# Every other block of a kernel's second reading loaded from ScalarE's DMA queue

## The chip, the cores and the metric

The kernel runs on one core of a Trainium2 chip. The metric is the device time of one execution in microseconds (us); the median of three runs of the kernel before is 816.93 us (816.64 to 818.3).

## What is computed

One layer of a graph network on 8192 nodes with 64 features, all in float32:

```python
h = jnp.maximum(_layernorm(x, axis=-1), 0.0)
A = adj.at[idx, idx].add(1.0)                     # adj is 8192 x 8192
d = jax.lax.rsqrt(A.sum(axis=1))
out = (d[:, None] * A * d[None, :]) @ (h @ W + b)
out = (out - out.mean(0)) * jax.lax.rsqrt(out.var(0) + 1e-5) * gamma + beta
x = x + jax.nn.leaky_relu(out, negative_slope=0.01)
```

The scale d of a column is known only when the whole row of that number has been summed. The matrix is 268 MB and does not fit on the chip, so a part of it is read twice: once for the row sums, and a second time for the product.

## The kernel before

**Blocks.** The matrix is cut into 16 x 16 blocks of 512 x 512 numbers, 1 MB each, named (g, c) by row and column; the host lays out a transposed copy, `adjt`, in which each block is contiguous. On the chip there are 25 slots of one block (`pool_t`). In the second reading 20 of them are in use by blocks; two hold x, and three were given over to the results and other data.

**The steps.** `make_steps` writes the list of all loads by hand, 315 of them. The first reading (`"tile"` and `"far"` steps, 259 loads) goes through the rows and sums each; blocks whose column scale is already known, or soon will be, stay in their slots and are multiplied there. The second reading (`"again"` steps, lines 112 to 121) holds the 54 blocks whose column scale was not known in time. It is numbered t = 0 to 55: t = 2 and 3 are the two halves of x (`"xt"`, 1 MB each), the other 54 are blocks in the order of rows 2, 3, ... 10, 0, 1. The last one, t = 55, block (1, 15), is split into two halves of 512 KB, each with a semaphore of its own, so that its product can start on the first half.

**The plan.** `make_plan` gives each load its slot, with the load that held the slot before (`ld["before"]`), and fixes the order in which TensorE (PE) takes the products, `pe_order`. Its times serve that order alone; at run time all waits are by semaphores. The products of the second reading are taken in the order of the loads.

**SyncE (SP)** issues all loads in the order of the list (lines 438 to 453). Before each it waits until the load that held the slot is done with: for a block of the second reading, that is the product of the earlier block (`used`, line 427).

**PE** runs `product` (lines 490 to 521): it waits for the block's semaphore and issues 16 matmuls. When a row of the output is finished, PE also runs a pair of small pieces for it, `spread_d` (line 545) and `other_half` (line 554), at places fixed in `make_chains`. These need ScalarE and VectorE (DVE) between them.

**ScalarE (ACT)** issues two small loads of constants at the start (lines 605 and 606), works through the steps of the first reading, takes the degree of row 15 (line 633, in the step t = 0 of the second reading, after PE's `degree` of that row, line 536), and then has only 16 copies to make, one for each row of the output:

```python
for f in range(G):
    act.wait_ge(d_mm, f + 1)
    if f >= 2:
        act.wait_ge(z_scaled, f - 1)
    nc.scalar.activation(dcol[f % 2], dps[:, 0:HALF], ACT.Copy).then_inc(d_ready, 1)
```

**The end.** After the last product come the statistics of the last row (lines 730 to 758), the activation (line 645), the sum with x (line 765) and six stores (line 456).

Of the kernel before, what the change touches and what calls it, by code (L numbers as in the profile page):

```python
# [9 lines left out]
G = N // TS  # L10
# [52 lines left out]
def row_order(g):  # L63


    lower, far = list(range(g)), far_pieces(g)
    lead, far = far[:2], far[2:]
    n = len(lower) + len(far)
    at = {-(-(i + 1) * n // g) - 1: c for i, c in enumerate(lower)}
    order = lead + [at[t] if t in at else far.pop(0) for t in range(n)]  # L70
    if g >= 2:
        order.remove(0)
        order.insert(order.index(1), 0)
    order += [g] + list(range(g + 1, g + BAND[g] + 1))
    if g == G - 1:
        order[-2:] = [g, g - 1]
    return order


def make_steps():  # L80

    steps = []

    def new_step(kind, g, c, t):
        ld = dict(n=len(steps), kind=kind, g=g, c=c, summed=None, far=None, product=None, split=None)
        steps.append(dict(n=len(steps), kind=kind, g=g, c=c, t=t, load=ld, block=0, deg=None, closes_row=False))
        return steps[-1]

    adds = fars = 0
    for g in range(G):  # L90
        order = row_order(g)
        blocks = sum(not isinstance(c, tuple) for c in order)
        nth = 0
        for t, c in enumerate(order):
            if isinstance(c, tuple):
                step = new_step("far", g, None, t)
                fars += 1
                step["load"]["piece"], step["load"]["far"] = c, fars
            else:
                step = new_step("tile", g, c, t)  # L100
                nth += 1
                step["block"] = nth
                adds += 1 if nth == 1 else 2
                step["load"]["summed"] = adds
                if nth == blocks:
                    step["load"]["split"] = g
                step["folds"] = nth == blocks - 1
                step["closes_row"] = nth == blocks
            if t == 0 and g >= 1:
                step["deg"] = g - 1  # L110
            step["fars"] = fars
    again = [(g, c) for g in AGAIN_ROWS for c in range(g + BAND[g] + 1, G)]
    again[XT_AT:XT_AT] = [None, None]
    half = 0
    for t, gc in enumerate(again):
        step = new_step("again" if gc else "xt", *(gc or (None, None)), t)
        if gc is None:
            step["load"]["half"] = half
            half += 1
        if t == 0:  # L120
            step["deg"] = G - 1
    steps[-1]["load"]["split"] = G
    return steps


# [183 lines left out]
def layer_kernel(nc, xn_dram, xt, adj, adjt, consts, out):  # L309
    fp32 = mybir.dt.float32  # L310
    ACT, ALU, AX = mybir.ActivationFunctionType, mybir.AluOpType, mybir.AxisListType
    steps = make_steps()
    products, pe_order, reserved = make_plan(steps)
    z_slots = reserved[1:]
    chains, finals, pe_program = make_chains(products, pe_order)
    loads = [s["load"] for s in steps]
# [8 lines left out]
    with ExitStack() as ctx:  # L325
# [3 lines left out]
        def sem(name):  # L329
            return ctx.enter_context(nc.semaphore(name))  # L330
# [38 lines left out]
        def z_chunks(t, n):  # L369
            return pool_t[:, z_slots[t // RB][0], t % RB:t % RB + n]  # L370
# [11 lines left out]
        slot_in = [sem(f"slot_in{s}") for s in range(SLOTS)]  # L382
        split_in = sem("split_in")
        x_in, const_in = sem("x_in"), sem("const_in")
        summed = sem("summed")
# [14 lines left out]
        def tile(ld):  # L400
            return pool_t[:, ld["slot"]]

        def piece(ld):
            k, parts, col, width, at = ld["piece"]
            return tile(ld).rearrange("p r k -> p (r k)")[:, 0:parts * width].rearrange("p (r k) -> p r k", r=parts)
# [12 lines left out]
        def wait_slot(eng, before):  # L418

            if before["summed"] is not None:  # L420
                eng.wait_ge(summed, before["summed"])
            if before["split"] is not None:
                eng.wait_ge(deg_mm, before["split"] + 1)
            if before["far"] is not None:
                eng.wait_ge(far_done, before["far"])
            if before["product"] is not None:
                eng.wait_ge(used, before["product"]["m"] + 1)
# [7 lines left out]
        @block.sync  # L435
        def _(sp):
            sp.dma_start(xn, xn_dram).then_inc(x_in, 16)
            for ld in loads:
                before = ld["before"]
                if before is not None:  # L440
                    wait_slot(sp, before)
                elif ld["slot"] in X_SLOTS or ld["slot"] == SCRATCH_SLOT:
                    sp.wait_ge(x_ready, CH)
                if ld["kind"] == "far":
                    sp.dma_start(piece(ld), piece_of(adj, ld)).then_inc(slot_in[ld["slot"]], 16)
                elif ld["kind"] == "xt":
                    sp.dma_start(tile(ld), xt[ld["half"]]).then_inc(slot_in[ld["slot"]], 16)
                elif ld["split"] is not None:
                    src = adjt[ld["g"], ld["c"]]
                    sp.dma_start(tile(ld)[:, 0:2], src[:, 0:2]).then_inc(slot_in[ld["slot"]], 16)  # L450
                    sp.dma_start(tile(ld)[:, 2:4], src[:, 2:4]).then_inc(split_in, 16)
                else:
                    sp.dma_start(tile(ld), adjt[ld["g"], ld["c"]]).then_inc(slot_in[ld["slot"]], 16)
            for e, (t, n) in enumerate(TAIL):
                sp.wait_ge(out_ready, e + 1)
                sp.dma_start(out[:, TS * t:TS * (t + n)], z_chunks(t, n)).then_inc(out_st, 16)
            sp.wait_ge(out_st, 16 * len(TAIL))
# [145 lines left out]
        @block.scalar  # L603
        def _(act):
            act.dma_start(cst[:], consts[:, 0:P + F + 2]).then_inc(const_in, 16)
            act.dma_start(scratch[:, 3, 0:P + F], consts[:, P + F + 2:2 * (P + F + 1)]).then_inc(const_in, 16)
            act.wait_ge(const_in, 32)
            for step in steps:
                t = prologue(step["n"], 0)
                if t is not None:  # L610
                    act.wait_ge(xc_ready, t + 1)
                    nc.scalar.activation(sq, xc, ACT.Square).then_inc(sq_ready, 1)
                t = prologue(step["n"], 3)
                if t is not None:
                    act.wait_ge(ht_tp, t + 1)
                    if t >= 1:
                        act.wait_ge(x_mm, t)
                    nc.scalar.activation(h_t.rearrange("p (q i) -> p i q", i=RB),  # L618
                                         h_tp[:].rearrange("p (i q) -> p i q", i=RB), ACT.Copy).then_inc(ht_ready, 1)
                if step["kind"] == "far":  # L620
                    ld, g = step["load"], step["g"]
                    wait_load(act, ld)
                    if g >= 2:
                        act.wait_ge(far_summed, g - 1)
                    k, parts, col, width, at = ld["piece"]
                    for r in range(parts):
                        last = nc.scalar.activation(piece(ld)[:, r], piece(ld)[:, r], ACT.Copy,  # L627
                                                    accum_out=farpart[:, g % 2, k + r, at:at + 1])
                    last.then_inc(far_done, 1)
                g = step["deg"]  # L630
                if g is not None and not far_pieces(g):
                    act.wait_ge(deg_mm, g + 1)
                    nc.scalar.activation(deg[:, g % 2], dps[:, 0:RB], ACT.Identity, bias=ones[:, 0:1]).then_inc(deg_ready, 1)  # L633
                if (step["g"], step["t"]) == EVAC_AT:
                    wait_slot(act, reserved[0][1])
                    act.wait_ge(used, first_main_end + 1)
                    nc.scalar.activation(zsave[:], acc[0][:], ACT.Copy).then_inc(saved, 1)
            for f in range(G):
                act.wait_ge(d_mm, f + 1)
                if f >= 2:  # L640
                    act.wait_ge(z_scaled, f - 1)
                nc.scalar.activation(dcol[f % 2], dps[:, 0:HALF], ACT.Copy).then_inc(d_ready, 1)  # L642
            act.wait_ge(ab_ready, 1)
            for t, n in TAIL:
                nc.scalar.activation(z_chunks(t, n), z_chunks(t, n), ACT.Prelu, bias=fin[:, 1:2], scale=fin[:, 0:1],
                                     alpha=SLOPE).then_inc(affine, 1)
# [144 lines left out]
```

## Time and profile before

| | us |
|---|---|
| median of 3 runs | 816.93 |
| profiled execution | 817.73 |
| its span, first to last instruction | 815.9 |
| PE busy in matmuls | 604.1 (74%) |
| VectorE busy | 527.1 (65%) |
| ScalarE busy | 135.5 (17%) |
| packets of SP's DMA queue, share of the 16 DMA engines' time | 98.7% |
| bytes moved, mean rate | 332.31 MB, 407 GB/s |

The profile shows one execution. "Busy" of an engine leaves out its waits and the time in which it issues DMAs. The DMA lines give how much of the time the core's 16 DMA engines had a packet in hand, and the bytes that they moved. A transfer is "landed" when its last engine has signalled it. In lists of instructions an engine's name with a q (SPq, ACTq) is its sequencer, which issues DMAs; the bracket at the end of a line is the time in which the engine stood idle before it, and what ended that.

### The profile page before, as it was taken

The page shows a single profiled execution, that of the slowest core. Times are in us where ns is not written, and L with a number is a line of the kernel's source. Part 1 is how long each engine was busy: PE and PEld are TensorE (multiplying, and loading weights), DVE is VectorE, ACT ScalarE, POOL GpSimd, SP SyncE. Part 2 cuts the span into 40 slices and gives each one's busy share as a digit, 9 for nine tenths or more (in the row PEclk, how much of TensorE's full clock was granted, in tenths as well). Part 3 has the DMA queues.
Part 4 walks back from the last instruction along what each step waited for, and adds up shares of the span by engine and source line. Part 5 has one row for each costly group of instructions (what it writes and reads, how often), then busy time and mean ns, then how long its engine had stood idle before and what let it go on. Part 6 is the DMA issues. An engine that isn't in the chain of part 4 may idle for free.

```text
span 815.9 us, 11697 instructions
## 1 busy us (share of the span) xinstructions
PE 604.1 (74%) x4836; PEld 467.6 (57%) x4836; DVE 527.1 (65%) x552; ACT 135.5 (17%) x181; POOL 65.6 (8%) x62
## 2 busy tenths in 40 slices
PE   0344556465656769797778896979898989999893
PEld 0233344253545657585657585858676666788661
DVE  1783874446465869898979889899999950100213
ACT  3704934342322020101010000000000000000102
POOL 0122010000000000100000101010100011111300
PEclk9999566868695959797969696989897989999997
DMA  9999999999999999999999999999999999999994
GB/s 370 422 419 420 421 420 420 422 418 420 403 423 414 420 412 415 412 417 415 419 391 422 371 415 367 414 415 408 420 420 421 418 419 421 420 419 422 420 419 164
DMA packets 50564, 332.31 MB, mean 407 GB/s; under 512 B 5456, under 2 KB 5712, under 8 KB 14416
## 3 DMA queue, kind: packets, MB, share of 16 engines
q1 hardware_dynamic: 50224, 331.37, 98.7%
q8 instruction: 39, 0.64, 0.3%
q10 hardware_dynamic: 288, 0.20, 0.1%
q14 instruction: 13, 0.11, 0.0%
HBM read 329.45 MB, written 2.10 MB: 406 GB/s over the span
## 4 chain that ended last, share of the span: by engine, by line
issue 32%; PE 25%; DVE 24%; DMA 14%; POOL 3%; ACT 1%; DVEq 0%; ACTq 0%; POOLq 0%; SPq 0%
PE acc L518 23%; DVE racc L670 19%; DMA tiles<-adjt_dram 13%; POOL tiles L467 2%; DMA tiles<-consts_dram 1%; PE dps L536 1%; POOL dinv L471 1%; DVE rs L682 1%; PE dps L545 1%; POOL y L475 1%; DVE tiles L710 1%; DVE tiles L701 1%; DVE tiles L703 0%; DVE rs L677 0%; PE acc L563 0%
## 5 line engine op out<-in xcount | busy, mean ns | idle before, releaser
L518 PE MATMUL acc<-tiles,y 128*64 128x256 f32 x4096 | 491.7, 400 | 40.9 <-POOL y L475 20.6
L670 DVE TENSOR_TENSOR racc<-racc,tiles 128x1024 f32<-128x1024 f32 x340 | 418.0, 1229 | 58.2 <-DMA tiles<-adjt_dram 37.5
L518 PEld LDWEIGHTS acc<-tiles,y 128*64 128x64 f32 x4096 | 356.3, 145 | 156.8 <-issue 49.5
L627 ACT ACTIVATE tiles<-tiles 128x2048 f32<-128x2048 f32 (+3 forms) x68 | 105.5, 1553 | 246.2 <-DMA tiles<-adj_dram 246.2
L530 PE MATMUL dps<-cst,tiles 128*128 128x1 f32 x256 | 49.9, 325 | 74.7 <-DMA tiles<-adjt_dram 74.7
L530 PEld LDWEIGHTS dps<-cst,tiles 128*128 128x128 f32 x256 | 48.8, 293 | 81.4 <-DMA tiles<-adjt_dram 81.4
L730 DVE TENSOR_TENSOR tiles<-acc,rs 128x256 f32<-128x256 f32 x16 | 6.7, 417 | 111.7 <-PE acc L518 111.7
L471 POOL TENSOR_TENSOR dinv<-deg,power 128x4 f32<-128x4 f32 x16 | 20.7, 1296 | 546.7 <-DVE deg L691 352.0
L536 PE MATMUL dps<-cst,rs 128*128 128x1 f32 x128 | 29.8, 354 | 26.5 <-DVE rs L682 26.5
L665 DVE TENSOR_TENSOR racc<-tiles 128x1024 f32<-128x1024 f32 x16 | 19.6, 1227 | 40.2 <-DMA tiles<-adjt_dram 39.6
L536 PEld LDWEIGHTS dps<-cst,rs 128*128 128x128 f32 x128 | 28.5, 328 | 27.7 <-DVE rs L682 27.7
L633 ACT ACTIVATE deg<-dps,cst 128x4 f32<-128x4 f32 x5 | 1.3, 263 | 246.4 <-PE dps L536 246.4
L572 PE MATMUL acc<-tiles 128*128 128x128 f32 x64 | 14.0, 387 | 23.6 <-ACT tiles L618 23.6
L563 PE MATMUL acc<-cst,tiles 128*128 128x128 f32 x32 | 8.4, 413 | 30.5 <-DVE tiles L716 30.5
L642 ACT ACTIVATE rs<-dps 128x256 f32<-128x256 f32 x16 | 6.1, 384 | 129.6 <-PE dps L545 122.8
L572 PEld LDWEIGHTS acc<-tiles 128*128 128x128 f32 x64 | 11.9, 277 | 26.8 <-ACT tiles L618 25.8
L563 PEld LDWEIGHTS acc<-cst,tiles 128*128 128x128 f32 x32 | 5.5, 207 | 32.3 <-issue 19.5
L481 POOL TENSOR_TENSOR racc<-cst,dinv 128x512 f32<-128x512 f32 x16 | 16.6, 1039 | 84.8 <-PE dps L545 84.8
L682 DVE TENSOR_TENSOR rs<-rs,tiles 128x512 f32<-128x512 f32 x32 | 22.1, 692 | 1.1
L467 POOL TENSOR_TENSOR tiles<-tiles,power 128x8 f32<-128x8 f32 x8 | 14.9, 1868 | 70.9 <-DVE tiles L711 70.9
L691 DVE SCALAR_TENSOR_TENSOR deg<-dps,farsum 128x4 f32<-128x4 f32 x11 | 1.8, 162 | 23.0 <-PE dps L536 23.0
L701 DVE TENSOR_REDUCE tiles<-tiles 128x8 f32<-128x512 f32 x8 | 5.5, 682 | 14.3 <-DMA tiles<-consts_dram 11.9
(41 smaller groups left out, 150.2 us busy)
## 6 DMA issues: line engine op xcount, KB each, us to landing
tiles<-adjt_dram SPq DMA_DIRECT2D x239, 1024.0 KB, 15.5
tiles<-adj_dram SPq DMA_DIRECT2D x45, 1024.0 KB, 17.7
tiles<-adjt_dram SPq DMA_DIRECT2D x34, 512.0 KB, 16.0
tiles<-adj_dram SPq DMA_DIRECT2D x12, 768.0 KB, 15.1
tiles<-xn_dram SPq DMA_DIRECT2D x1, 2048.0 KB, 8.1
tiles<-xt_dram SPq DMA_DIRECT2D x2, 1024.0 KB, 17.6
out_dram<-tiles SPq DMA_DIRECT2D x4, 256.0 KB, 2.6
out_dram<-tiles SPq DMA_DIRECT2D x2, 512.0 KB, 2.7
```

Source lines behind the costliest of these rows:

```text
L467: nc.gpsimd.tensor_tensor(rstd, var, power[:], ALU.pow).then_inc(rstd_ready, 1)
L471: nc.gpsimd.tensor_tensor(dinv[:, g], deg[:, g % 2], power[:, 0:RB], ALU.pow).then_inc(dinv_ready, 1)
L481: nc.gpsimd.tensor_tensor(spread[f % 2].rearrange("p (k i) -> p k i", i=P), ident.unsqueeze(1).to_broadcast([P, RB, P]), dinv[:, ch["g"]]. ...
L518: mm = nc.tensor.matmul(row[F * h:F * (h + 1), :], y[:, RB * u["c"] + k, :], tile(ld)[:, k, HALF * h:HALF * (h + 1)], start=opens and k == ...
L530: nc.tensor.matmul(dps[:, r:r + 1], tile(ld)[:, k, P * r:P * (r + 1)], ones[:, 0:1], start=k == 0 and r == 0, stop=False)
L536: mm = nc.tensor.matmul(dps[:, r:r + 1], rs[:, P * r:P * (r + 1)], ones[:, 0:1], start=False, stop=r == RB - 1)
L563: mm = nc.tensor.transpose(h_tp[:, P * r:P * (r + 1)], xc[:, 2 * r:2 * r + 2, :].rearrange("p b f -> p (b f)"), ident)
L572: mm = nc.tensor.matmul(h_mm[:, P * r:P * (r + 1)], h_t[:, P * r:P * (r + 1)], w2, start=True, stop=True)
L627: last = nc.scalar.activation(piece(ld)[:, r], piece(ld)[:, r], ACT.Copy, accum_out=farpart[:, g % 2, k + r, at:at + 1])
L665: nc.vector.tensor_tensor(racc[:], tile(ld)[:, 0:2], tile(ld)[:, 2:4], ALU.add).then_inc(summed, 1)
L670: nc.vector.tensor_tensor(racc[:], racc[:], tile(ld)[:, 2 * a:2 * a + 2], ALU.add).then_inc(summed, 1)
L682: nc.vector.tensor_tensor(rs[:], rs[:], tile(ld)[:, k], ALU.add).then_inc(summed, 1)
```

## The change

Every "again" load with an odd t, but for the last one, is marked for ScalarE's queue; these are t = 1, 5, 7, ..., 53, 26 of them. SP passes over them. ScalarE issues them after its work for the first reading, in their order, each after the same wait for its slot as before, and the 16 copies are put between them: a copy f comes ahead of the first such load whose slot is freed by one of the last three products before the row's end (`finals[f]["end"]`). Slots, semaphores, the order of the products and everything else are as before.

```diff
@@ make_steps
+        if gc and t % 2:
+            step["load"]["queue"] = "act"
...
-    steps[-1]["load"]["split"] = G
+    steps[-1]["load"]["split"], steps[-1]["load"]["queue"] = G, "sp"
@@ SyncE
             for ld in loads:
                 before = ld["before"]
+                if ld["queue"] == "act":
+                    continue
@@ ScalarE
-            for f in range(G):
+
+            def spread_copy(f):
                 act.wait_ge(d_mm, f + 1)
                 if f >= 2:
                     act.wait_ge(z_scaled, f - 1)
                 nc.scalar.activation(dcol[f % 2], dps[:, 0:HALF], ACT.Copy).then_inc(d_ready, 1)
+
+            f = 0
+            for ld in loads:
+                if ld["queue"] == "act":
+                    while f < G and ld["before"]["product"]["m"] > finals[f]["end"] - 3:
+                        spread_copy(f)
+                        f += 1
+                    wait_slot(act, ld["before"])
+                    act.dma_start(tile(ld), adjt[ld["g"], ld["c"]]).then_inc(slot_in[ld["slot"]], 16)
+            for f in range(f, G):
+                spread_copy(f)
```

## Rows read from the trace of the kernel before

**Rows 1.** The page's span in 40 slices, 20.4 us each: PE, DMA, rate
```profile
PE   0344556465656769797778896979898989999893
...
DMA  9999999999999999999999999999999999999994
GB/s 370 422 419 420 421 420 420 422 418 420 403 423 414 420 412 415 412 417 415 419 391 422 371 415 367 414 415 408 420 420 421 418 419 421 420 419 422 420 419 164
```

**Rows 2.** Table by stretch: busy us of each engine, PE clock, DMA share, GB/s
```profile
core 0: us, PE busy (x) PEld busy (x) DVE busy (x) ACT busy (x) POOL busy (x), PEclk, DMA share, GB/s
660.00:680.00 20.00, 17.46 (x131) 11.97 (x132) 3.75 (x6) 0.26 (x1) 3.61 (x4) 0.83 1.01 420
680.00:790.00 110.00, 106.93 (x1020) 81.08 (x1016) 15.35 (x47) 5.76 (x15) 14.55 (x14) 1.00 1.01 421
790.00:796.00 6.00, 5.47 (x50) 3.04 (x46) 0.00 (x0) 0.00 (x0) 0.00 (x0) 1.00 1.00 415
796.00:801.00 5.00, 3.95 (x36) 2.43 (x38) 0.00 (x0) 0.00 (x0) 0.00 (x0) 1.00 0.52 211
```

**Rows 3.** Timeline of PE, 786 to 806 us: start, length, line, count, idle before
```profile
788.14 5.38 PE L518 MATMUL acc<-tiles,y 128*64 128x256 f32 x48
794.05 1.95 PE L518 MATMUL acc<-tiles,y 128*64 128x256 f32 x16 [0.53 <-DMA tiles<-adjt_dram]
796.53 1.95 PE L518 MATMUL acc<-tiles,y 128*64 128x256 f32 x16 [0.54 <-DMA tiles<-adjt_dram]
799.00 1.95 PE L518 MATMUL acc<-tiles,y 128*64 128x256 f32 x16 [0.52 <-DMA tiles<-adjt_dram]
800.77 0.60 PE L545 MATMUL dps<-racc,cst 128*64 128x256 f32 x4
801.21 1.90 PE L518 MATMUL acc<-tiles,y 128*64 128x256 f32 x16
```

**Rows 4.** Timeline of all engines, 640 to 720 us, PE's lines and one of ACT
```profile
659.40 1.95 PE L530 MATMUL dps<-cst,tiles 128*128 128x1 f32 x16
...
663.89 1.86 PE L536 MATMUL dps<-cst,rs 128*128 128x1 f32 x8 [2.54 <-DVE rs L682]
...
665.68 23.40 PE L518 MATMUL acc<-tiles,y 128*64 128x256 f32 x192
...
665.79 0.26 ACT L633 ACTIVATE deg<-dps,cst 128x4 f32<-128x4 f32 x1 [39.70 <-PE dps L536]
...
702.63 17.50 PE L518 MATMUL acc<-tiles,y 128*64 128x256 f32 x160
```

**Rows 5.** Timeline of SP's sequencer, 640 to 680 us: its DMA issues
```profile
646.99 2.06 SPq L453 DMA_DIRECT2D tiles<-adjt_dram  x2
650.46 2.53 SPq L447 DMA_DIRECT2D tiles<-xt_dram  x2
654.40 24.74 SPq L453 DMA_DIRECT2D tiles<-adjt_dram  x10
```

**Rows 6.** Line 453 from 600 to 800 us: issue times in ns, issue to landing
```profile
L453 SPq DMA_DIRECT2D tiles<-adjt_dram x69: 327/328/6297, 601.0 to 772.6; - x69
...
DMA to landing us min/median/max: 13.0/22.3/30.5
```

**Rows 7.** DMA issues in the first 12 us: KB each, us to landing
```profile
tiles<-xn_dram SPq DMA_DIRECT2D x1, 2048.0 KB, 8.1
cst<-consts_dram ACTq DMA_DIRECT2D x1, 97.0 KB, 8.3
tiles<-consts_dram ACTq DMA_DIRECT2D x1, 96.0 KB, 10.6
```

**Rows 8.** Timeline of the start, both queues' first issues
```profile
0.73 0.40 ACTq L605 DMA_DIRECT2D cst<-consts_dram  x1
...
0.74 0.39 SPq L437 DMA_DIRECT2D tiles<-xn_dram  x1
```

**Rows 9.** Table by stretch, as rows 2, at the start
```profile
3.00:7.00 4.00, 0.00 (x0) 0.00 (x0) 0.00 (x0) 0.00 (x0) 0.00 (x0) 1.00 0.99 411
7.00:11.00 4.00, 0.00 (x0) 0.00 (x0) 0.00 (x0) 0.00 (x0) 0.00 (x0) 1.00 1.00 413
11.00:15.00 4.00, 0.00 (x0) 0.00 (x0) 1.55 (x3) 1.42 (x2) 0.00 (x0) 1.00 1.01 426
```

**Rows 10.** Timelines of ACT (third and fourth copy) and of SP (load t = 21)
```profile
694.02 0.38 ACT L642 ACTIVATE rs<-dps 128x256 f32<-128x256 f32 x1 [1.92 <-DVE tiles L730]
696.59 0.39 ACT L642 ACTIVATE rs<-dps 128x256 f32<-128x256 f32 x1 [2.18 <-PE dps L545]
...
693.50 0.33 SPq L453 DMA_DIRECT2D tiles<-adjt_dram  x1
```

More of the change, by code:

```diff
@@ L84, in new_step @@
     def new_step(kind, g, c, t):
-        ld = dict(n=len(steps), kind=kind, g=g, c=c, summed=None, far=None, product=None, split=None)
+        ld = dict(n=len(steps), kind=kind, g=g, c=c, summed=None, far=None, product=None, split=None, queue="sp")
         steps.append(dict(n=len(steps), kind=kind, g=g, c=c, t=t, load=ld, block=0, deg=None, closes_row=False))
```

## The prediction

> **What bounds the kernel now.** I read the span in slices first [rows 1]: the DMA engines are at 9 tenths or more in 39 of 40 slices, and from slice 32, about where the second reading begins, the rate stays at 418 to 422 GB/s. PE is at 9 tenths there too, so slices alone don't say which of the two decides. The table by stretch [rows 2] comes next: from 680 to 790 us the DMA share is 1.01 and PE is busy 106.93 of 110 us. ScalarE, to which the change gives work, is busy 5.76 us of that stretch. Then the timeline of PE at the end [rows 3]. Up to 788 us PE has no wait for a load; it works off blocks that have long landed. Behind the 48 matmuls at 788.14 it has caught up: the last three whole blocks start at 794.05, 796.53 and 799.00, each behind an idle time of 0.52 to 0.54 us that a landing ended. Their distance, 2.48 us, is the time of one block on the DMA engines. So the end of this kernel is: blocks land one by one, 2.48 us apart; PE needs under 2 us for each; and from the start at 799.00 there are still two products and the small pieces at 800.77, up to 801.21 + 1.90 = 803.11 us. Everything behind that is a fixed chain. The DMA engines set the end, PE stands 2 us behind them.
>
> **What the DMA engines have to move doesn't change.** The same 54 blocks and two halves of x go through the same 16 engines. A second queue can move the end only in three ways: the engines get idle; they get faster or slower with two queues; or the blocks land in another order, which matters where PE has no blocks in store, at the end.
>
> **Part 1: 26 issues leave SP.** SP's issues took 0.33 us at best and 6.30 us at most in this stretch [rows 6]. But blocks land 13.0 to 30.5 us after their issue, 5 to 12 blocks deep at 2.48 us. SP is that far ahead, nobody waits for its sequencer, and faster issuing is worth 0. If that cover were gone, an issue would be worth its 0.33 us.
>
> **Part 2: ScalarE's first loads come later.** SP issued t = 0 and 1 at 647 to 649 us [rows 5]. ScalarE comes to its loads only behind the degree of row 15, at 665.79 + 0.26 = 666.05 us [rows 4], so t = 1 is issued 17 us later and t = 5 and 7 some 10 us later. Do the engines run dry? Row 15's closing block was seen by PE at 659.40 with its first half [rows 4], so with the second about 660.6 (an estimate, half of 2.48 on top). Behind it SP has t = 0, the two halves of x, t = 4 and t = 6 queued before 660, since none of their slots depends on the degree. That is five blocks, work until 660.6 + 5 x 2.5 = 673. ScalarE's first three loads join at 666 to 668. The cover is some 5 us; cost 0, and if it were gone, at most what lies between 673 and the first landing. PE doesn't need t = 1 before it has made ten products from 665.68 on (192 matmuls, twelve products, in 23.40 us), so not before 685; the block lands around 673.
>
> **Part 3: waits on ScalarE.** Behind each of its slot waits stand the next copy and the next loads. The copies are wanted by PE's next small pieces. A load ahead of a copy has its slot freed at least three products before the row's end, and a product takes 17.50 / 10 = 1.75 us [rows 4], so the slot wait has ended when the copy is wanted. What is left is an issue in the copy's way, 0.33 us (SP's best) to 0.40 us [rows 8], for 16 copies: 0 to 6.4 us of PE's time if every copy met one. I take 0: the copies come in few groups, mostly with one load between groups. A row's copy that waits for its `spread_d` holds up the load behind it in turn. The worst is t = 21: SP issued it at 693.50; ScalarE comes to it behind its fourth copy, 696.59 + 0.39 = 696.98 [rows 10], 3.5 us later. With 13 us or more of queue that costs 0, 3.5 us without it. SP's long issues occur in a stretch with, by the median, 22.3 / 2.48 = 9 blocks queued on its one queue [rows 6]; half of the blocks go to each now, so I take none for ScalarE.
>
> **Part 4: the speed of the engines with two queues.** The trace has both at work only at the start. From 3 to 11 us, with ScalarE's small loads among SP's large ones, the share was 0.99 and 1.00 at 411 and 413 GB/s, and 426 GB/s in the next 4 us with SP alone [rows 9]. So the bounds are 413 against 421, 2% or 2.6 us on the 133 us from 668 to 801, and on the other side what PE allows (below). I take 0: the small loads, with 97 KB / 128 = 0.76 KB in a partition, are unlike the blocks with 8 KB, and the engines had no idle time in either case. On this point the Trainium skill ("DMA: Bandwidth & Descriptors", section "Issuing engines are not separate DMA queues") says that DMAs from several engines interleave on the same 16 DMA engines, and that starting them from several saves only the sequencer's time; by that sentence alone the change would be worth nothing in either direction, which is the second rival below.
>
> **Part 5: the order of landing, the term that decides.** How do two queues share? At the start ScalarE's 97 KB were issued at 0.73 us and SP's 2048 KB at 0.74 us [rows 8]. They landed 8.3 and 8.1 us later [rows 7]. A twentieth of the bytes took as long as the rest, so neither queue is served first; both advance in turns, row by row. With blocks of equal size on both, a block then takes 2 x 2.48 = 4.96 us, and two land together. ScalarE has 26 blocks. SP has 26 between the halves of x and the last, too. Before, with t = 0, x and x behind the closing block, SP would be through with x at 660.6 + 3 x 2.5 = 668.1 us; ScalarE's first bytes come between 666.4 (one issue behind 666.05) and 668.1 (2 us, as in the first loads). So both start their 26 blocks at about the same time and end them together, with t = 55 alone behind them. The pairs are (t = 51, 52) and (t = 53, 54).
>
> For PE this means: t = 51 and 52 are both there at 794.05, where t = 52 landed before; their products are through at 794.05 + 2 x 1.75 = 797.6. t = 53, on which it would have started at 796.53, comes with t = 54 at 799.00. From there PE needs one product more than before: 799.00 + 1.75 + (803.11 - 799.00) = 804.86 us. The price is **1.75 us**. The last block's landing doesn't change (its halves have been there since about 801.5) and no longer decides.
>
> The bounds of this term: if ScalarE begins 1.7 us before SP is through with x, it is a third of a block ahead and t = 53 lands 0.85 us earlier, so 0.9 us is left. If it begins 1 us after, SP gains 0.4 of a block, t = 54 is first and the rest of t = 53 shares with t = 55: 1.0 us later, 2.75 us in all.
>
> **Sum.** 0 + 0 + 0 + 0 + 1.75 = 1.75 us on the profiled execution: 817.73 becomes 819.5. That execution is 0.80 us over the median of the runs, 816.93, so the median becomes 818.7 us, +0.21%, with 817.8 to 819.7 as the bounds of this case.
>
> **Rivals.**
> (1) Faster: two queues in turn fill gaps within the engines' service. For it speaks that 421 GB/s is below the 426 seen at the start; against it a share of 1.01, no gap. It would have to win the 1.75 us back first, and a faster DMA soon meets PE: with all blocks in store PE saves its waits from 791 on (0.5 x 3 + 0.2) and 0.2 us on each of three products, some 2.4 us. Beyond 0.2% it decides from a rate 2.5% higher (3.4 of 133 us). It gives 814.5 to 815.3 us. Chance 0.07.
> (2) No change: the engines take whole blocks in turn, or ScalarE's queue runs half a block or more ahead, so that blocks land one by one in the old order. Then nothing is paid: 816.9, up to 817.5 us. Against it stand rows 7. The Trainium skill (same page, section "Queues, rings and completion order") has an engine drain a whole packet of some 9 to 17 descriptors from one queue before it turns to the next; an engine's part of a block could be one such packet, and blocks would then alternate whole. Chance 0.25.
> (3) Slower by more: two interleaved streams of blocks lower the rate by 1 to 2%: 1.3 to 2.6 us on top of 1.75, 820.0 to 821.3 us. Chance 0.12.
> (4) The clock: PE now stands idle about 1.4 us between the pairs at the end. The granted clock was 1.00 through all the waits of 0.5 us, and fell (mean 0.83 from 660 to 680 us) behind an idle time of 2.54 us [rows 2, 4]. If it fell from 2.4 to 1.2 GHz, the last three products would double: 5 us more, 824. Chance 0.04.
>
> **How the numbers follow.** The forecast has 0.52, the rivals 0.07, 0.25, 0.12, 0.04. A measurement of this kernel can tell 0.2%, 1.63 us, from no change; the forecast lies just beyond that. Of its bounds, 0.9 to 2.75 us, 60% lie above: slower 0.31 + 0.12 + 0.04 = 0.47; same 0.21 + 0.25 = 0.46; faster 0.07. The range from 815.8 to 821.3 us takes in rivals 2 and 3 and leaves out most of 1, and 4.
>
> **What would show it.** In the profile after: ScalarE's queue with about 26 MB; a DMA share of 1.00 from 660 to 796 us; the last waits of PE about 5 us apart, with two products behind each; the last product starting some 1.75 us later. Waits 2.48 us apart would be rival 2. A DMA share under 1 around 666 us would break part 2, waits of PE for a copy (line 642) part 3. A new GB/s between 680 and 790 us decides part 4.

## The result and the profile after

The changed kernel takes 821.38 us (median of 7 runs, 820.25 to 822.18), beside 818.30 us for the kernel before in the 7 runs shown with it (816.64 to 819.96; the three of them known at the prediction had a median of 816.93). The ratio is 1.0039, with a 95% interval from 1.0023 to 1.0054: slower by some 3.2 us, where 1.75 us were forecast. The median lies 0.08 us over the upper end of the range.

The profiled execution took 821.89 us with a span of 820.1 us. First the page's slices, as in [rows 1], and its DMA queues (packets, MB, share of 16 engines):

```profile
PE   0344556464756778797888887979897999999883
...
DMA  9999999999999999999999998999999999999993
GB/s 372 422 421 420 420 419 418 420 419 419 402 422 419 418 401 420 389 412 416 419 401 413 370 424 352 424 408 408 419 420 420 420 420 420 420 420 421 420 413 126
...
q1 hardware_dynamic: 46480, 304.11, 90.3%
q10 hardware_dynamic: 4032, 27.46, 8.1%
```

ScalarE's queue (q10) carries its 26 blocks (27.26 MB; the other 0.20 MB are the two loads of constants), and the slices of the second reading look as before: the engines are full at 420 GB/s. The table by stretch says the same in figures, beside [rows 2]:

```profile
666.00:680.00 14.00, 13.88 (x112) 9.26 (x114) 0.12 (x2) 0.26 (x1) 3.62 (x4) 0.88 1.02 421
680.00:790.00 110.00, 104.97 (x992) 77.64 (x988) 13.97 (x44) 5.77 (x15) 14.57 (x14) 1.00 1.01 420
790.00:796.00 6.00, 4.67 (x48) 3.13 (x46) 1.37 (x4) 0.00 (x0) 0.00 (x0) 1.00 1.02 425
796.00:801.00 5.00, 3.99 (x38) 2.42 (x36) 0.00 (x0) 0.00 (x0) 0.00 (x0) 1.00 0.80 330
801.00:806.00 5.00, 4.98 (x46) 3.07 (x44) 0.00 (x0) 0.39 (x1) 0.00 (x0) 1.00 0.10 39
```

420 GB/s stand against 421, no gap opens around 666 us, and the granted clock is 1.00 to 806 us. The last row is the new thing: the DMA engines are almost done at 801 us, and PE is busy for the whole of the next 5 us. The timeline of PE shows with what, and answers [rows 3]:

```profile
787.21 1.95 PE L522 MATMUL acc<-tiles,y 128*64 128x256 f32 x16 [0.47 <-DMA tiles<-adjt_dram]
...
789.72 1.95 PE L522 MATMUL acc<-tiles,y 128*64 128x256 f32 x16
...
793.06 3.67 PE L522 MATMUL acc<-tiles,y 128*64 128x256 f32 x32 [1.33 <-DMA tiles<-adjt_dram]
797.74 7.37 PE L522 MATMUL acc<-tiles,y 128*64 128x256 f32 x64 [1.01 <-DMA tiles<-adjt_dram]
804.94 0.60 PE L549 MATMUL dps<-racc,cst 128*64 128x256 f32 x4
805.37 1.90 PE L522 MATMUL acc<-tiles,y 128*64 128x256 f32 x16
```

Before, the last wait for a block ended at 799.00 with two products behind it. Now the last one that the timeline shows ends at 797.74, and 64 matmuls, four products (t = 51 to 54), follow as one piece, then the small piece and the last product. The waits are 4.7 to 5.9 us apart, not 2.48.

The trace also records when each of the 16 signals of a block came in, one from each DMA engine. The last of the 16, in us, for the last blocks:

```
            before     after
t = 49      786.24    793.02  (ScalarE's queue after)
t = 50      789.02    789.00
t = 51      791.51    797.70  (ScalarE's)
t = 52      794.01    793.97
t = 53      796.49    801.39  (ScalarE's)
t = 54      798.95    798.93
t = 55, 1   800.18    801.70
t = 55, 2   801.43    802.94
```

t = 51 lands not with t = 52 but 3.7 us behind it. PE takes the blocks in the order of t, so t = 52 lies ready while it waits for 51. t = 53 comes last but for t = 55: it lands at 801.39, and PE, through with 51 and 52, starts on it at 801.44. So t = 51 and t = 53 hold PE up one after the other, t = 53 by little: the four products took 7.37 us, where four without a wait take 7.11 (shown below in the run with the last blocks on SyncE's queue).

The profiled executions can be set against each other with this. The last product ended at 801.21 + 1.90 = 803.11 us before, 1.68 us behind the last landing, and ends at 805.37 + 1.90 = 807.27 us now, 4.33 us behind it. So of the 4.16 us by which it ends later, 2.65 belong to the order of landing. The other 1.51 us stand in the last landing itself; the first reading, which the change doesn't touch, ended later in this execution: t = 0, the first block behind it, landed at 664.72 us, before at 662.98. From there to the last landing it is 138.22 us now and was 138.45 before, so the engines lost nothing. The experiments show how much the first reading varies.

### The profile page after: what moved, and what is told of

The parts are those of the page before. It is cut to its first block, busy times and chain, and to the rows that moved or that the text cites. A ratio compares the mean times of both kernels' runs of the same rounds, so it can differ in the third digit from the quotient of the medians.

```text
span 820.1 us, 11697 instructions
## 1 busy us (share of the span) xinstructions
PE 605.1 (74%) x4836; PEld 463.4 (57%) x4836; DVE 527.1 (64%) x552; ACT 135.5 (17%) x181; POOL 65.0 (8%) x62
## 4 chain that ended last, share of the span: by engine, by line
issue 32%; DVE 24%; PE 22%; DMA 17%; POOL 3%; ACT 1%; DVEq 0%; ACTq 0%; POOLq 0%; SPq 0%
PE acc L522 20%; DVE racc L686 19%; DMA tiles<-adjt_dram 16%; POOL tiles L471 2%; DMA tiles<-consts_dram 1%; POOL dinv L475 1%; DVE rs L698 1%; PE dps L540 1%; POOL y L479 1%; PE dps L549 1%; DVE tiles L726 1%; DVE tiles L717 1%; DVE tiles L719 0%; DVE rs L693 0%; PE acc L567 0%
## 5 line engine op out<-in xcount | busy, mean ns | idle before, releaser
L534 PE MATMUL dps<-cst,tiles 128*128 128x1 f32 x256 | 48.1, 318 | 75.2 <-DMA tiles<-adjt_dram 75.2
L534 PEld LDWEIGHTS dps<-cst,tiles 128*128 128x128 f32 x256 | 47.0, 283 | 81.9 <-DMA tiles<-adjt_dram 81.5
```

The source lines that it names most:

```text
L534: nc.tensor.matmul(dps[:, r:r + 1], tile(ld)[:, k, P * r:P * (r + 1)], ones[:, 0:1], start=k == 0 and r == 0, stop=False)
```

## The experiments

The theory from here on: the DMA engines are as fast as before, and the whole loss is the place of ScalarE's blocks in the order of landing, set by a lag of its queue (the amount by which it is behind SyncE's). Rivals: a lower rate with two queues; issues and copies on ScalarE; a later end of the first reading. A wait at the end is measured in each run as the time from the last landing to the end of the last product, less the 1.68 us of the kernel before; "price" below is this difference. Ratios are to the kernel before on the same chip.

**The change once more, beside the kernel before.**

> The change as it is, once more, beside the kernel before on the same chip. Theory (order): the whole loss is that ScalarE's queue lags SyncE's by some 0.7 of a block, so that t = 51 lands about 3.7 us behind t = 52 and PE makes four products and the last one behind its last wait; 2.7 us over the kernel before, ratio about 1.0033. Rival (rate): two queues cost the engines some of their speed; then GB/s from 680 to 790 us is below 421 by about 2%. Rival (first reading): the 2.9 us by which the first reading ended later in the changed kernel's profile belong to the change; then the idle of PE before line 534 in row 15 ends near 662 us here too.

Measured: 1.0037 (1.0024 to 1.0049). The profile has 420 GB/s from 680 to 790 us, and PE's end as in the first:

```profile
797.43 7.39 PE L522 MATMUL acc<-tiles,y 128*64 128x256 f32 x64 [1.29 <-DMA tiles<-adjt_dram]
804.64 0.60 PE L549 MATMUL dps<-racc,cst 128*64 128x256 f32 x4
805.08 1.90 PE L522 MATMUL acc<-tiles,y 128*64 128x256 f32 x16
```

The last product ends at 805.08 + 1.90 = 806.98, the last landing is at 802.15: a price of 3.15 us, ratio and profile agree. t = 53 landed at 801.10, its product began at 801.14. The rate rival falls: from the landing of t = 0 to the last one it is 138.15 us. So does the first reading: row 15's closing block lets PE start line 534 at 660.73 us here, at 662.29 in the first profile and at 659.40 in that of before [rows 4]; the profiles of the kernels below, alike up to there, have 658.8 to 661.8. So executions differ by some 3 us before the second reading begins; 23 runs of the kernel before lie between 815.96 and 820.14 us. What makes the first reading vary was not looked into.

**The last blocks all from SyncE's queue.**

```diff
-        if gc and t % 2:
+        if gc and t % 2 and t < 37:
```

> Only odd t under 37 go to ScalarE's queue (17 blocks); the last 19 blocks all come from SyncE's queue in their order. Order theory: the pairing happens where PE still has blocks in store and costs nothing; PE's last waits are 2.5 us apart and end with t = 52, 53, 54 again; time as before, ratio 0.9995 to 1.0007. Rate rival: two thirds of the loss stay, ratio about 1.002. A loss in ScalarE's issues or copies would stay too, about 1.002.

Measured: 1.0008 (0.9996 to 1.0020), no difference. PE's end has the old shape, one product per wait of half a microsecond, behind four products in 7.11 us that waited for nothing:

```profile
790.93 7.11 PE L522 MATMUL acc<-tiles,y 128*64 128x256 f32 x64
798.56 1.95 PE L522 MATMUL acc<-tiles,y 128*64 128x256 f32 x16 [0.51 <-DMA tiles<-adjt_dram]
801.02 1.95 PE L522 MATMUL acc<-tiles,y 128*64 128x256 f32 x16 [0.52 <-DMA tiles<-adjt_dram]
802.80 0.60 PE L549 MATMUL dps<-racc,cst 128*64 128x256 f32 x4
803.23 1.90 PE L522 MATMUL acc<-tiles,y 128*64 128x256 f32 x16
```

The last landing is at 803.47, the last product ends at 805.13: price 0.0 us. 17 of the 26 blocks still go through ScalarE, with the same start and the same lag. While PE has blocks in store, none of it costs. So issues and copies on ScalarE are not the loss, nor is the second queue as such.

**ScalarE's queue starts later.** One wait more ahead of its first load:

```diff
             f = 0
+            act.wait_ge(used, 190)
             for ld in loads:
```

> ScalarE waits for one more product (the 190th use) before its first load, so that its queue starts about 5.3 us later and lags by some 2 blocks more; no work is added and the engines stay busy. Order theory: t = 53 lands last of all, t = 51 2.5 us before it; PE waits from t = 49 on and has a chain of seven products behind it; 5.5 us over the kernel before (ratio 1.0067), 2.8 us over the change. Rate rival: as the change, 1.0033, or slightly less.

Measured: 1.0062 (1.0050 to 1.0074), some 2 us more than the change. Nothing was added but time on an engine that had it to spare; the rate is 421 GB/s from 680 to 790 us. PE:

```profile
792.12 1.95 PE L522 MATMUL acc<-tiles,y 128*64 128x256 f32 x16 [0.48 <-DMA tiles<-adjt_dram]
...
796.49 10.81 PE L522 MATMUL acc<-tiles,y 128*64 128x256 f32 x96
807.13 0.60 PE L549 MATMUL dps<-racc,cst 128*64 128x256 f32 x4
807.57 1.90 PE L522 MATMUL acc<-tiles,y 128*64 128x256 f32 x16
```

PE's last idle time now ends with t = 47, which landed at 792.08. From there it has eight products to make, t = 47 to 54, and nearly no pause: t = 49 landed at 796.36 and t = 51 at 800.13, both just ahead of their products at 796.49 and 800.18. t = 53 was the last block to land, at 803.21. Price 809.47 - 803.21 - 1.68 = 4.6 us, a little under the 5.5 expected.

**t = 1 back to SyncE.**

```diff
-        if gc and t % 2:
+        if gc and t % 2 and t > 1:
```

> t = 1 alone goes back to SyncE, ScalarE has 25 blocks. Its queue then has one block less and SyncE's one more, so the lag of 0.7 of a block turns into a lead of about 1.3 blocks: t = 51 and t = 53 land early, and t = 52 lands 5 us before the last landing. Order theory: PE's last wait ends with t = 52, and three products and the last one lie behind it; 1.0 us over the kernel before (ratio 1.0013), 1.6 us under the change. Rate rival: no difference to the change, ratio 1.0033.

Measured: 1.0011 (0.9998 to 1.0024). The lag has become a lead: t = 53 landed at 795.57, t = 52 at 795.40 and t = 54 at 797.87.

```profile
787.00 0.70 PE L511 MATMUL acc<-tiles,cst 128*128 128x256 f32 x2 [0.87 <-DMA tiles<-adjt_dram]
...
791.95 8.90 PE L522 MATMUL acc<-tiles,y 128*64 128x256 f32 x80 [0.53 <-DMA tiles<-adjt_dram]
800.68 0.60 PE L549 MATMUL dps<-racc,cst 128*64 128x256 f32 x4
801.11 1.90 PE L522 MATMUL acc<-tiles,y 128*64 128x256 f32 x16
```

PE's last wait is now for one of SyncE's blocks, t = 50 at 791.91, with five products from there on, its own among them; the blocks t = 51 to 54 had all landed when it came to them, t = 52 by 0.05 us. Last landing 800.35, end 803.01: price 0.98 us, where 1.0 was expected. One block moved out of 26 takes away two thirds of the loss, though 25 still go through the second queue.

**ScalarE's queue starts earlier, with all its 26 blocks.** This changes the start alone. t = 1, block (2, 9), is issued ahead of the degree of row 15, and the loop passes over it:

```diff
+                if step["kind"] == "again" and step["t"] == 0:
+                    act.wait_ge(used, 188)
+                    ld = next(o for o in loads if o["queue"] == "act")
+                    wait_slot(act, ld["before"])
+                    act.dma_start(tile(ld), adjt[ld["g"], ld["c"]]).then_inc(slot_in[ld["slot"]], 16)
                 if g is not None and not far_pieces(g):
                     act.wait_ge(deg_mm, g + 1)
...
-                if ld["queue"] == "act":
+                if ld["queue"] == "act" and (ld["g"], ld["c"]) != (2, 9):
```

> The same 26 blocks on ScalarE's queue, but t = 1 is issued as soon as the 188th product is done, ahead of the degree of row 15 instead of behind it: some 4.9 us earlier. If the lag comes from the late start of ScalarE's queue, 4.9 / 2.48 = 2 blocks turn the lag of 0.65 into a lead of 1.3, t = 53 lands about 3 us ahead of t = 54, and the price is 1.0 us as with t = 1 on SyncE: ratio 1.0012, 1.6 us under the change. If the lag has another cause (unequal turns of the two queues, SyncE's issues in front), it stays at 1.0033 to 1.0039.

Measured: 1.0014 (1.0002 to 1.0026). The timeline of all engines from 655 us, and then PE's at the end:

```profile
660.02 0.33 ACTq L639 DMA_DIRECT2D tiles<-adjt_dram  x1
...
666.44 0.26 ACT L642 ACTIVATE deg<-dps,cst 128x4 f32<-128x4 f32 x1 [39.72 <-PE dps L540]
```

```profile
796.52 5.40 PE L522 MATMUL acc<-tiles,y 128*64 128x256 f32 x48 [0.98 <-DMA tiles<-adjt_dram]
801.75 0.60 PE L549 MATMUL dps<-racc,cst 128*64 128x256 f32 x4
802.18 1.90 PE L522 MATMUL acc<-tiles,y 128*64 128x256 f32 x16
```

The last block landed at 801.43 us, to the hundredth as in the profile of before, and the last product ends at 804.08: 0.97 us later. t = 53 landed at 797.73, ahead of t = 54 at 798.95. The only thing that differs from the change is when ScalarE's queue begins: t = 1 is issued at 660.02 us, and t = 5 at 666.50, about as before. The price is 1.7 to 2.2 us lower for it. The two ratios' intervals overlap a little (1.0002 to 1.0026 here, 1.0024 to 1.0049 for the change once more), so the profiles carry this.

The packets in the trace show the same without PE. Count the blocks that SyncE has moved beyond x, and take off those that ScalarE has moved. With the change this is 1.05 blocks at ScalarE's first packet, 1.01 at 680 us and 1.02 at 790; what the start had set stayed. In the run with the later start it is 2.32 at 680 us and 2.29 at 790. Here it is -1.29 at the first packet (ScalarE leads) and -0.63 and -0.66 later: between 668.6 and 669.95 us ScalarE's queue had nothing to move, since t = 5 was issued no earlier. So the same 26 blocks with another start give lags of -0.66, 1.0 and 2.3 blocks and prices of 1.0, 2.7 to 3.2 and 4.6 us. The start is the cause.

**Two blocks alone on ScalarE's queue.**

```diff
-        if gc and t % 2:
+        if gc and t in (1, 29):
```

> Only t = 1 and t = 29 go to ScalarE's queue. Order theory: nothing is out of order where PE waits; time as before, ratio 0.9993 to 1.0007. It also measures the start of an idle queue by itself: in the changed kernel's trace the first bytes of t = 1 came 3.5 us after its issue and it landed 9.4 us after it. If that belongs to a queue that starts beside a busy one, t = 29 lands 8.5 to 9.5 us after its issue too; if it belongs to the queue's first large load alone, t = 29 lands about 7 us after its issue (2 us and one block at half speed).

Measured: 1.0005 (0.9991 to 1.0019), no difference. Both starts can be read here. First the timeline's issues of ScalarE, then the DMA queues from 706.6 to 710 us (packets, MB, share), then line 656's time from issue to landing:

```profile
663.46 0.34 ACTq L656 DMA_DIRECT2D tiles<-adjt_dram  x1
706.65 0.33 ACTq L656 DMA_DIRECT2D tiles<-adjt_dram  x1
```

```profile
q1 hardware_dynamic: 195, 1.43, 100.7%
```

```profile
DMA to landing us min/median/max: 9.5/10.0/10.5
```

In the 3.4 us behind the issue of t = 29 the engines took packets of SyncE's queue alone (there is no line of q10 in that window); its first packet is at 710.16, 3.5 us behind the issue. For t = 1 it was 666.89 - 663.46 = 3.4 us. So it isn't the first load alone: both times the queue had been idle, the other kept the engines busy, and the first turn came some 3.5 us after the issue. t = 29 landed 10.5 us behind its issue: 3.5 us, a block at half speed (4.96 us), and 2 us between the engines, whose signals of one block don't come in together.

**t = 1 and t = 5 back to SyncE.**

```diff
-        if gc and t % 2:
+        if gc and t % 2 and t > 5:
```

> t = 1 and t = 5 go back to SyncE; ScalarE has 24 blocks and its queue leads by some 3.3 blocks instead of 1.3. Order theory: a lead costs as a lag does, since SyncE's last blocks t = 50, 52 and 54 then land behind all of ScalarE's, 2.5 us apart, and PE has their five products and the last one behind t = 50: 2.0 us over the kernel before, ratio 1.0024, so more than with t = 1 alone (1.0011 measured). If only a late ScalarE costs, it is no more than that: 1.0011 or less.

Measured: 1.0038 (1.0023 to 1.0054). A lead does cost as a lag does; the size was under-rated. In PE's timeline

```profile
790.47 0.70 PE L511 MATMUL acc<-tiles,cst 128*128 128x256 f32 x2 [0.87 <-DMA tiles<-adjt_dram]
791.10 1.95 PE L522 MATMUL acc<-tiles,y 128*64 128x256 f32 x16
792.96 10.56 PE L522 MATMUL acc<-tiles,y 128*64 128x256 f32 x96
803.35 0.60 PE L549 MATMUL dps<-racc,cst 128*64 128x256 f32 x4
803.78 1.90 PE L522 MATMUL acc<-tiles,y 128*64 128x256 f32 x16
```

the last wait is for t = 48, which landed at 790.42, one of SyncE's blocks earlier than expected, with seven products from there on. The end is at 805.68, the last landing at 800.14: price 3.9 us.

All kernels together, by how their two queues stood to each other at the end:

```
                                 price in the profile    ratio
SyncE alone at the end                   0.0             1.0008
SyncE alone at the end, 2 blocks        -0.6             1.0005
ScalarE leads, 24 blocks                 3.9             1.0038
ScalarE leads, 25 blocks                 1.0             1.0011
ScalarE leads, 26, early start           1.0             1.0014
the change: ScalarE lags                 2.7, 3.2        1.0039, 1.0037
ScalarE lags more                        4.6             1.0062
```

(The -0.6 is no gain: there the last half block landed 2.27 us behind the half before it, instead of 1.24, so PE had less left to do behind it.) None of them beats the kernel before. The engines are full either way, and of the orders that were run, blocks landing in the order of t cost least.

## Why the prediction was partly wrong

**What bounds the kernel** held: the DMA engines, full to the end, with PE 2 us behind them.

**Part 1, SyncE's issues**, held: nothing got faster because SyncE was relieved.

**Part 2, the later first loads**, held as far as it went: the share is 1.02 from 666 to 680 us, and PE waits for no block there.

**Part 3, ScalarE's waits and copies**, held: the load t = 21 was issued at 697.32 us (696.98 forecast), and nobody waited for it. Some issues of ScalarE did get long, contrary to what I took, but cost nothing:

```profile
L656 ACTq DMA_DIRECT2D tiles<-adjt_dram x26: 334/334/2283, 667.3 to 754.5; - x26
```

**Part 4, the rate**, held: 420 against 421 GB/s, and 138.2 us against 138.45 from the landing of t = 0 to the last (138.1 to 138.3 in the other runs with two queues, but for the 139.45 of that with two blocks alone, whose last half came late). What the Trainium skill says in "DMA: Bandwidth & Descriptors", section "Issuing engines are not separate DMA queues", agrees with these rates: the DMAs of both share the same engines and nothing was gained. What doesn't follow from it is that nothing is lost.

**Part 5, the order of landing**, had the path and missed the size. The two queues do share evenly: in each 6 us from 672 to 792 the engines moved 1.16 to 1.25 MB (of 2^20 bytes) for ScalarE and 1.17 to 1.23 for SyncE. And the end of PE hangs on t = 53 as I said, with its product, that of t = 54 and the last behind it. I had t = 53 land 801.43 - 799.00 = 2.43 us ahead of the last landing. It landed 1.55 us ahead in the first profile and 1.05 in the second, so 0.88 and 1.38 us later; with the 1.75 that makes 2.63 and 3.13, and the prices were 2.65 and 3.15.

The step that failed is the start that this landing was worked out from: ScalarE's first bytes between 1.7 us ahead of SyncE's end of x and level with it, at the latest 1 us behind it. They came 2.7 us behind it. By the packets x's bytes were through at 668.06 us, and ScalarE's first packet was at 670.74. Two things are in that. I put the first bytes at 0.33 to 2 us behind the first issue, the 2 us from the start of the kernel, where the engines had only just begun; the issue was at 667.27 us, so it took 3.5. And I took SyncE to be through with x when x lands; its last signal came at 669.69, 1.6 us behind its bytes. The queues of the 3.5 us behind the issue:

```profile
q1 hardware_dynamic: 202, 1.47, 101.2%
issues: line engine op xcount, KB each, median us to landing
tiles<-adjt_dram ACTq DMA_DIRECT2D x3, 1024.0 KB, 14.5
```

Three blocks had been issued, and not one packet of q10 is there. SyncE alone went on to t = 4, which landed at 673.09; t = 1 landed at 676.63. So ScalarE began one block behind, not level, and stayed there, since both queues then move at the same pace: 1.02 blocks at 790 us by the packets, 3.1 to 4.1 us by the landings up to t = 51, where the slowest of 16 engines counts. The pairs at the end were (49, 52) and (51, 54), not (51, 52) and (53, 54), and t = 53 shared the engines with t = 55.

The measured 2.65 lies near the 2.75 us that stood as the upper bound. That is in part luck: the bound was worked out for a lag of 0.4 of a block, and the lag was 1.0.

**The rivals.** (1) and (3), another rate, did not occur. (2), whole blocks in turn, did not: t = 1 had its first packet at 670.74 us and the first of its 16 signals at 674.98. The engine of that packet thus took at least 4.2 us for its part, signal included (the last signal of t = 53 came 0.65 us behind ScalarE's last packet), and a block that has the engines for itself takes 2.48. The turns of 9 to 17 descriptors that the Trainium skill gives as typical ("DMA: Bandwidth & Descriptors", section "Queues, rings and completion order") did not show as whole blocks one after another. The other form of (2), a lead of half a block that costs nothing, is not borne out either: with a lead of 0.66 of a block the price was 1.0 us. (4), the clock, did not: 1.00 to 806 us.

**The numbers.** The ratio says 3.2 us, the forecast was 1.75 with 0.9 to 2.75 as its bounds. The range was also laid around a median of three runs that was 1.4 us under that of seven, well within the spread of that kernel's own runs: the upper end of 821.3 was missed by 0.08 us. The chance of slower, 0.47, was too low by the same term: with a start 3.5 us behind the issue, the forecast would have been clear of 1.63 us.

## What to carry to other kernels

Where the DMA engines are full, as here, a second queue moved no byte earlier; it reorders landings, two at a time, and a reader that takes blocks in a fixed order pays for it wherever it has no blocks in store, above all at the end. A split between queues was therefore free here in the middle and not in the last blocks, and its price swings with the lag or the lead of one queue over the other: count the blocks that each still has when the second begins. Take the start of an idle queue from a place where the engines are busy, not from the start of the kernel, and don't take a landing for the end of a transfer's bytes.

## What was not expected of the hardware

An idle queue's first packet came 3.4 to 3.5 us after its issue while the other queue kept all 16 engines busy (667.27 to 670.74, 663.46 to 666.89, 706.65 to 710.16, 660.02 to 663.43 us), and 2.8 us after it in the run with the later start (672.40 to 675.16). The queue need not be idle at the issue: in the run with the early start, t = 5 was issued at 666.50 us while t = 1 was still moving, and its first packet came at 669.95, 3.4 us later too. At the start of the kernel it was 2.0 us (0.73 to 2.70); SyncE's own first packet came 1.0 us after its issue there (0.74 to 1.75). Why is open; no run here looked into an engine.
